# Casting expert weights to bfloat16 in DRAM ahead of the routed stage of an attention and mixture-of-experts kernel

### What does this kernel compute?

```python
x = x + _L0_xattn_ref(_layernorm(x), ctx_1024, Wq, bq, Wk, bk)
x = x + _L0_ffn_ref(_layernorm(x), gate_w, w1, w2, w3, sw1, sw2, sw3, expert_bias)

def _grouped_swiglu(xr, w1, w2, w3, group_sizes):
    xb = xr.astype(bfloat16)
    h = silu(ragged_dot(xb, swapaxes(w1).astype(bfloat16), group_sizes))
    h = h * ragged_dot(xb, swapaxes(w3).astype(bfloat16), group_sizes)
    return ragged_dot(h, swapaxes(w2).astype(bfloat16), group_sizes)

def _L0_ffn_ref(x, gate_w, w1, w2, w3, sw1, sw2, sw3, expert_bias):
    scores = sigmoid(xt @ gate_w.T)
    _, sel = top_k(scores + expert_bias, 2)
    ...
    routed_in = xt[tok_idx] * scores_sorted[:, None]
    routed_out = _grouped_swiglu(routed_in, w1, w2, w3, num_tokens_per_expert)
    shared = silu(xt @ sw1.T) * (xt @ sw3.T) @ sw2.T
    out = shared.at[tok_idx].add(routed_out)
```

### What does the change do?

Two internal DRAM tensors in bfloat16 are added. In GpSimd's loop over the 32 dispatched tiles of the shared stage, each of the first 24 tiles is followed by one DMA that casts a piece of an expert's weights from float32 in DRAM to bfloat16 in DRAM: half of the up weights, the other half, or the down weights. Before the first load of the routed stage GpSimd waits for all 24. The loads read the bfloat16 tensors.

```diff
         self.d_wup, self.d_wdn, self.g_w = ring("d_wup", 2), ring("d_wdn", 2), one("g_w")
+        self.d_half = one("d_half")
...
+    up_d, down_d = dram("up_d", [E, P, DC, 2 * HID], BF16), dram("down_d", [E, P, HC, D], BF16)
...
             def load_up(e):
                 for cs in (slice(0, DC // 2), slice(DC // 2, DC)):
-                    eng.dma_start(m.we_u[:, e % 2, cs, :], w13[e][:, cs, :]).then_inc(s.d_wup[e % 2], 16)
+                    eng.dma_start(m.we_u[:, e % 2, cs, :], up_d[e][:, cs, :]).then_inc(s.d_wup[e % 2], 16)
 
             def load_down(e):
-                eng.dma_start(m.we_d[:, e % 2], w2[e]).then_inc(s.d_wdn[e % 2], 16)
+                eng.dma_start(m.we_d[:, e % 2], down_d[e]).then_inc(s.d_wdn[e % 2], 16)
+
+            def cast_piece(n):
+
+                e, k = n // 3, n % 3
+                if k < 2:
+                    cs = slice(k * DC // 2, (k + 1) * DC // 2)
+                    eng.dma_start(up_d[e][:, cs, :], w13[e][:, cs, :]).then_inc(s.d_half, 16)
+                else:
+                    eng.dma_start(down_d[e], w2[e]).then_inc(s.d_half, 16)
 
             for t in range(NT):
...
                         m.dsp[t % 2 * TOPK + k][:], None).then_inc(s.d_dsp[t % 2 * TOPK + k], 16)
+                if t < 3 * E:
+                    cast_piece(t)
 
 
             for t in range(GD):
                 eng.wait_ge(s.d_g[t], 16)
+            eng.wait_ge(s.d_half, 16 * 3 * E)
             eng.wait_ge(s.p_up, ITEMS * (NB - 1) + 2)
             load_up(0)
```

### Where does the old version spend its time?

One profiled execution on the slowest core, in us unless ns is written; L12 is line 12 of the kernel. 1 busy time (PEld: TensorE's weight loads), 2 busy tenths in 40 slices (PEclk: granted clock), 3 DMA queues, 4 the chain that ended last, 5 costly groups with the idle time before them and its releaser, 6 DMA issues.

```text
span 1899.8 us, 27776 instructions
## 1 busy us (share of the span) xinstructions
PE 1831.3 (96%) x9391; PEld 1367.6 (72%) x9391; DVE 776.9 (41%) x1346; ACT 539.1 (28%) x742; POOL 198.4 (10%) x310
## 2 busy tenths in 40 slices
PE   8799999999999999999999799999999969999999
PEld 6588888888878778877878455555555535688887
DVE  5666666557633222222312124332222213365665
ACT  6544444444334232333322112111111112111110
POOL 0001110111102111111102000000000000122221
PEclk9899999999999999999999899999999989999999
DMA  6445554447544244334426942857258682277774
GB/s 237 165 139 186 186 164 159 158 149 244 184 137 168 98 141 133 107 109 144 137 80 189 220 130 67 161 128 185 68 124 175 140 179 56 86 253 266 251 256 156
DMA packets 195630, 299.95 MB, mean 158 GB/s; under 512 B 86064, under 2 KB 125104, under 8 KB 191408
## 3 DMA queue, kind: packets, MB, share of 16 engines
q1 hardware_dynamic: 180368, 223.72, 37.9%
q0 software_dynamic: 15136, 74.46, 15.0%
HBM read 207.69 MB, written 107.48 MB: 166 GB/s over the span
## 4 chain that ended last, share of the span: by engine, by line
PE 90%; DMA 3%; issue 2%; DVE 2%; ACT 1%; SPq 1%; POOL 0%; POOLq 0%; ACTq 0%; DVEq 0%
PE ps_a L1423 13%; PE ps_b L1423 10%; PE ps_b L1505 10%; PE ps_a L1361 9%; PE ps_b L1361 9%; PE ps_c L1491 9%; PE ps_a L1491 9%; PE ps_a L1542 6%; PE ps_c L1542 6%; PE ps_d L1335 3%; DMA we<-in_w 3%; PE ps_c L1329 2%; PE ps_d L1517 1%; PE ps_c L1436 1%; PE ps_c L1437 1%
## 5 line engine op out<-in xcount | busy, mean ns | idle before, releaser
L1491 PE MATMUL ps_c<-we,rt_gt 128*128 x1136 | 264.2, 314 | 28.7 <-POOLq L663 28.1
L1423 PE MATMUL ps_a<-xt,wu 128*128 128x512 f32 x1152 | 266.1, 390 | 0.0
L1491 PE MATMUL ps_a<-we,rt_gt 128*128 x1136 | 264.2, 314 | 0.0
L1423 PEld LDWEIGHTS ps_a<-xt,wu 128*128 128x128 f32 x1152 | 215.6, 188 | 44.7
L1423 PE MATMUL ps_b<-xt,wu 128*128 128x512 f32 x960 | 224.1, 392 | 0.0
L1423 PEld LDWEIGHTS ps_b<-xt,wu 128*128 128x128 f32 x960 | 180.8, 189 | 38.3
L1505 PE MATMUL ps_b<-we,rt_ht 128*128 x852 | 196.1, 380 | 11.5 <-issue 7.9
L1226 DVE TENSOR_TENSOR rt_rh<-rl_sil,ps_a 128x352 bf16<-128x352 f32 x142 | 67.6, 517 | 322.0 <-ACT rl_sil L860 322.0
L1491 PEld LDWEIGHTS ps_c<-we,rt_gt 128*128 128x128 bf16 x1136 | 109.0, 98 | 81.6 <-issue 29.4
L1505 PEld LDWEIGHTS ps_b<-we,rt_ht 128*128 128x128 bf16 x852 | 82.9, 97 | 114.5 <-issue 36.3
L860 ACT ACTIVATE rl_sil<-ps_c 128x352 f32<-128x352 f32 x142 | 58.1, 461 | 341.3 <-PE ps_a L1491 341.3
(11 more groups left out here) (189 smaller groups left out, 2408.7 us busy)
## 6 DMA issues: line engine op xcount, KB each, us to landing
we<-in_w POOLq DMA_DIRECT2D x16, 1408.0 KB, 16.5
y_d<-rl_y SPq DMA_DIRECT2D x71, 256.0 KB, 2.0
rows_xraw<-in_xt SPq DMA_DIRECT2D x32, 512.0 KB, 4.4
rows_xr<-in_x SPq DMA_DIRECT2D x32, 512.0 KB, 3.6
x_d<-rows_xr SPq DMA_DIRECT2D x32, 512.0 KB, 3.5
xt_d<-rows_x2t SPq DMA_DIRECT2D x32, 512.0 KB, 3.6
hid_xo<-x_d SPq DMA_DIRECT2D x32, 512.0 KB, 5.0
last_st<-xt_d SPq DMA_DIRECT2D x56, 256.0 KB, 4.0
```

The costliest lines, as they stand in the source:

```text
L1423: ins = eng.matmul(bank[:, i], m.wu[k][:, hw, c, :], xb[:, hx, c, :], start=first and c == 0, stop=last and c == DC - 1)
L1491: ins = eng.matmul((m.pc, m.pa)[i // 2][:, i % 2, 0:HALF], m.gt[t % GR][:, c, :], m.we_u[:, buf, c, i * HALF:(i + 1) * HALF], start=c == 0 ...
```

### How fast was the old version?

| what | value |
|---|---|
| time, median of 3 | 1905.12 us (1903.88 to 1905.64) |
| the profiled execution's own time | 1901.61 us |
| its span in the profile | 1899.8 us |
| TensorE (PE) busy | 1831.3 us, 96% |
| VectorE (DVE) busy | 776.9 us, 41% |
| ScalarE (ACT) busy | 539.1 us, 28% |
| GpSimd (POOL) busy | 198.4 us, 10% |
| hardware-driven DMA queue | 223.72 MB, 37.9% of 16 DMA engines |
| software-driven DMA queue (GpSimd's) | 74.46 MB, 15.0% of 16 DMA engines |
| share of the chain that ended last | PE 90%, DMA 3%, issue 2%, DVE 2% |

### Faster or slower?

The kernel now needs 1.5% more time.

The changed kernel takes 1937.57 us (median of 4, 1922.83 to 1958.22) against 1905.15 us. One of the four, the profiled execution of 1958.22 us, counts as slow, and the other three (1922.83 to 1941.02, median 1934.11) give the ratio: 1.015, 95% interval 1.0109 to 1.019. So the kernel became 1.5% slower, by 29 us, where 20 us less were forecast. They are therefore also read from the kernel with the casts alone, further down.

The account below looks back on a forecast made before the run. The prediction took TensorE, busy for 96% of the span, as the bound: 19 us from shorter weight waits plus 2 to 3 us from fewer half-speed matmuls, less 1 us of loss, gave 1885 us, 20 us less, range 1871 to 1905.

Parts of the forecast that it names:

- the two waits for weights: Routed stage: TensorE waits 17.0 and 11.1 us on GpSimd's hand-over; forecast to shrink by 12.5 and 6.8 us, together 19 us.
- a plain load of the same size: Load hb of 1536 KB landing in 9.2 us against 15.4 for the casting down load; ratio 0.6 applied to weight loads.
- the second wait: Routed stage: a 15.28 us down load, then a 16.13 us up load; forecast to end at 1534.5 instead of 1547.05.
- fewer half-speed matmuls: Routed stage: shorter pauses should leave TensorE fewer slow matmuls after them, 2 to 3 us more gain by estimate.
- the price of the casts: Shared stage: 24 casts of about 8.5 us, 200 us of transfers, were to fit the DMA engines with 1 us of loss.
- the mean DMA share of the stage: Shared stage: 0.38 in a 60 us window; one cast per some 15 us tile was to raise it to 0.95.
- The allowance of 1 us: Shared stage: loss allowed because casts share their queue with the scatters, which ScalarE needs only two tiles later.
- The prediction's case for a slower kernel: Shared stage: casts saturate DMA, 48 activation loads land 4 us later, a quarter reaches TensorE: 48 us lost, chance 0.15.
- the row that ScalarE was already waiting 57.9 us for these loads: Profile row before the change, cited for the activation loads as a ground for a possible slower outcome.

### Why was the prediction wrong?

**The main cause.** The casts delayed the loads of the next block's activations while TensorE needed them at once. These loads landed in at most 5.9 us before and in up to 22.1 us with the casts beside them, and TensorE, which had never waited for them, then waited 56.1 us in five blocks, each time before the gate product, which scores the next block's tokens for the experts. With the casts alone, and float32 loads as before, the kernel took 1963.94 us, a ratio of 1.0314; its loads landed in up to 20.9 us, and its shared stage took 573.2 us for 519.5 before. With the same 24 casts in the second half of the blocks, from block 1 on, no such wait was left, the shared stage was back at 519.9 us, and the kernel took 1885.49 us, almost exactly the forecast. So what cost the time was when the casts ran, not that they ran.

**The gain was right.** The prediction said that the two waits for weights, 28.1 us in all, would shrink by 6.8 and 12.5 us, by a plain load of the same size that lands in 9.2 us where the casting load took 15.4. That leaves 8.8 us; 9.4 were measured (11.1 fell to 5.1 us, 17.0 to 4.3 us), the down load landed in 9.0 us, and the routed stage with its hand-over got 20.1 us shorter. The chain had shown rightly that the second wait hung on two loads in a row. The 2 to 3 us that the prediction added for fewer half-speed matmuls were not measured apart: the stage gained 1.4 us more than the waits alone.

**The step that failed** is the price of the casts. The prediction added their transfer time to the mean DMA share of the stage, came to 0.95, "just inside what the engines have", and allowed 1 us of loss. With the casts alone the shared stage lost 53.7 us. The transfer time itself, 8.5 us a cast, was not too low: by the packets in the trace an engine spends some 7 us on its share of a cast, by estimate (8 packets of 0.85 us, or 3 of 2.4 us). The step failed in three other ways.

- A DMA share is a mean, and the casts came in bursts. In the changed kernel the share was 0.64 over 640 to 700 us, but 1.02 in the first 10 us of them, where the DMA engines were full and TensorE did nothing: it waited for an activation load caught in the burst, which took 19.5 us. With the casts in the second half of the blocks the share over a block was 0.80 and nothing stood still: there the casts met only loads that were needed later, which landed in at most 11.8 us.
- The deadline was not looked up. TensorE's work on a block is six items of some 11 us. The activations of the next block are read by the gate product after item 2, where the block itself needs them only after item 5. With the gate product moved one item later, and the casts left where they were, the wait for the activations fell to 5.1 us (56.1 in the changed kernel, 36.0 with the casts alone) and the time to 1898.12 us.
- The allowance of 1 us was argued for the scatters, which share GpSimd's queue. The loads that suffered are in SyncE's queue. The Trainium skill says of this, in "DMA: Bandwidth & Descriptors", section "Issuing engines are not separate DMA queues", that DMAs started by different engines run on the same 16 DMA engines and interleave; the landings agree, with 5.9 us at most without the casts in the other queue and 22.1 us with them.

**The prediction's case for a slower kernel had the mechanism.** It said that the casts might saturate the DMA engines and named the victim, the activation loads that ScalarE waits for; its chance of 0.15 was too small. That its time, about 1933 us, lies so near the measured 1934 to 1938 us is in part luck. It let every load land 4 us later and a quarter of that reach TensorE. The median landing rose by 0.5 us only (3.9 to 4.4), and a few loads in each of five blocks, up to 16 us late, did the harm. What the prediction had in hand for a larger chance was the row that ScalarE was already waiting 57.9 us for these loads, a sign that little slack lay ahead of them.

**Bytes or rows.** Two variants issued each cast as several DMAs, with the same bytes at the same places in GpSimd's program. With short rows (packets of 2816 and 2048 B) the kernel took 1907.09 us, with long rows (11264 and 24576 B) 1924.06 us. From the second block on they were alike: the longest landing was 9.4 us in both, and TensorE's waits were 7.5 and 7.0 us, where the casts alone, unsplit, had 17.8 and 20.3 us, and the changed kernel in its longest execution 17.7 and 39.1 us. So there the splitting was enough, and the bytes as such did not cause most of the wait; why it helps, no run shows. In the first block the longest landing was 11.5 us with short rows and 21.2 us with long ones, and the difference of TensorE's waits, 22.2 against 9.0 us, lies there. The Trainium skill's page "DMA: Bandwidth & Descriptors", section "Queues, rings and completion order", says that each DMA engine goes round between its queues packet by packet and drains a packet before it switches. By it a 2 KB packet of a load would wait for one long packet of the cast at each turn. The first block agrees with that, the later ones, where long packets did no harm, don't show it, and no run here shows the order of packets on one engine.

**The clock added to it.** The shared stage got 74.7 us longer in the profiled execution, while its new waits are 56.1 + 6.2 = 62.3 us; with the casts alone it was 53.7 us, with waits of 36.0 + 5.1 = 41.1 us. So some 12 us came on top in both. While TensorE stood still in 640 to 650 us the granted clock was 0.50, the lower of its two levels (1.2 against 2.4 GHz), and the gate products after that wait took 0.43 us each at first and 0.23 us from 660 us on, where the clock was 1.00 again. After the five waits there were 44 such slow products in all, which makes some 9 us by estimate (44 x 0.20). Where no wait was left, with the casts in the second half of the blocks from block 1 on, the clock was 1.00 in each block from 590 us on.

### What carries over to other kernels?

Before bulk transfers are put under a busy stage, look for the small loads of that stage with the shortest time between issue and use, and place the bulk where none of them is under way: here the same 24 casts cost some 59 us or nothing. A mean DMA share below 1 is no proof that there is room: look at the share in short windows, at the landing times of the small loads, and at the first reader of what they bring. Where a bulk transfer can't be moved, cut it into several DMAs, with short rows if that can be had: here the first brought 1934 to 1938 us down to 1924.06, and the two together to 1907.09.

### What did the runs show of the hardware?

The time of a converting load matched the bytes that it read and not those that it wrote. The packets of 12288 B written by the loads of down weights took 0.93 us by the median from float32 and 0.46 us from bfloat16, and such a load of 1536 KB landed in 15.4 and in 9.0 us, the latter as a plain load of the same size did (9.0). No run parts the reading from the converting.

A cast from DRAM to DRAM beside other traffic landed in 12.2 us for 1408 KB written, and in 17 us (1408 KB and 1536 KB alike, by the median) where two were queued together, in the kernel with the casts in the second half of blocks 1 to 6.

An activation load of 256 KB, which lands in 3.9 us by the median, took up to 22.1 us beside such a cast in another engine's queue. In 10 us stretches of that landing (610 to 620 us) and of a later one (640 to 650 us) the DMA share was 1.02.
